# Taking the first and the last norm tile by tile, and loading the parameters behind the first x

### Which function is being tuned?

```python
def _layernorm(x, axis=-1, eps=1e-05):
    m = jnp.mean(x, axis=axis, keepdims=True)
    v = jnp.var(x, axis=axis, keepdims=True)
    return (x - m) / jnp.sqrt(v + eps)

# ffn: h = silu(x @ w_gate) * (x @ w_up); of each 4 neighbours keep the 2 of largest magnitude; h @ w_down
# mamba: xn = rmsnorm(x) * norm_w; skip = xn @ W_skip.T; u = silu(conv(xn @ W_in.T) + conv_b)
#        delta = softplus(u @ Wd1.T @ Wd2.T + bd2); A = -exp(A_log)
#        h_t = exp(delta_t * A) * h_(t-1) + delta_t * u_t * B_t; y_t = sum over n of h_t * C_t
#        (y + u * W_D) * silu(skip) @ W_out.T
x = x + 0.5 * ffn(_layernorm(x))
x = x + mamba(_layernorm(x))
x = x + 0.5 * ffn(_layernorm(x))
```

### What does the change do?

For the norms 0 and 23 (`plan.alone`) centring, squaring, the sum of squares and the scaling go tile by tile, each tile with its own semaphore step, and the high part of a tile begins when that tile is scaled. The three parameter loads (128 KB, 94 KB and 512 KB) are issued behind x of batch 0 and the first six raw weights. The wait for them on TensorE and VectorE, and on ScalarE the wait with the two passes that make -exp(A_log), stand at the start of the tick of the third norm (tick 50).

```diff
+        self.alone = (0, len(norms) - 1)
...
-            for dst, src in ((small[:], small_in), (wbc[:], wbc_in), (wd2[:], wd2_in)):
-                sp.dma_start(dst, src).then_inc(sem["params_loaded"], 16)
             load_x(0)
             for n in range(RAWS - 2):
                 load_raw(n)
+            for dst, src in ((small[:], small_in), (wbc[:], wbc_in), (wd2[:], wd2_in)):
+                sp.dma_start(dst, src).then_inc(sem["params_loaded"], 16)
...
             def sum_squares(key):
-                pe.wait_ge(sem["squares_ready"], key[1] + 1)
-                quarters(key, sq)
+                i = key[1]
+                if i not in plan.alone:
+                    pe.wait_ge(sem["squares_ready"], i + 1)
+                    quarters(key, sq)
+                    return
+                bank = side_bank(key)
+                for k in range(KD):
+                    if k < KD - 1:
+                        pe.wait_ge(sem["squared_tile"], tile_of(i, k))
+                    else:
+                        pe.wait_ge(sem["squares_ready"], i + 1)
+                    mm = nc.tensor.matmul(bank[2 * N * k:2 * N * (k + 1), :], ones[:], sq[:, k, :], start=True, stop=True)
+                    mm.then_inc(sem["quarter_ready" if k < KD - 1 else "side_ready"], 1)
...
-            pe.wait_ge(sem["params_loaded"], 16 * PARAMS)
             pe.wait_ge(sem["const_ready"], CONSTANTS)
             for tick in range(plan.ticks):
+                if tick == plan.norm_m[0]:
+                    pe.wait_ge(sem["params_loaded"], 16 * PARAMS)
...
             def input_high(i):
-                act.wait_ge(sem["scaled"], plan.norm_of[ORDER[i]] + 1)
+                norm = plan.norm_of[ORDER[i]]
+                if norm not in plan.alone:
+                    act.wait_ge(sem["scaled"], norm + 1)
...
                 for k in range(KD):
+                    if norm in plan.alone and k < KD - 1:
+                        act.wait_ge(sem["scaled_tile"], tile_of(norm, k))
+                    if norm in plan.alone and k == KD - 1:
+                        act.wait_ge(sem["scaled"], norm + 1)
...
             def squares(i):
+                if i in plan.alone:
+                    for k in range(KD):
+                        if k < KD - 1:
+                            act.wait_ge(sem["centred_tile"], tile_of(i, k))
+                        else:
+                            wait_read(act, ("mean", i))
+                        nc.scalar.activation(sq[:, k, :], zm[:, k, :],
+                                             ACT.Square).then_inc(sem["squared_tile" if k < KD - 1 else "squares_ready"], 1)
+                    return
...
+                if tick == plan.norm_m[0]:
+                    negative_a()
...
             def centre(key):
...
+                if key[1] in plan.alone:
+                    for k in range(KD):
+                        nc.vector.tensor_tensor(zm[:, k, :], x[:, k, :], bank_of(key)[:],
+                                                ALU.subtract).then_inc(sem["centred_tile"] if k < KD - 1 else read_of(key), 1)
+                    return
...
             def scale(i):
...
+                elif i in plan.alone:
+                    for k in range(KD):
+                        nc.vector.tensor_tensor(zm[:, k, :], zm[:, k, :], rs,
+                                                ALU.mult).then_inc(sem["scaled_tile" if k < KD - 1 else "scaled"], 1)
```

More of the change, by code:

```diff
@@ L325, in build @@
             "magnitude_ready", "compared",
-            "squares_ready", "quarter_ready", "root_ready", "scaled", "high_part_ready", "normed_ready",
+            "centred_tile", "squared_tile", "scaled_tile", "squares_ready", "quarter_ready", "root_ready", "scaled", "high_part_ready", "normed_ready",
             "decay_ready", "input_ready", "state_ready", "weighted_ready", "sum_ready",
@@ L356, in conv_of, with tile_of @@
             return cv[e % 2][:] if b else du[:, e, :]
+        def tile_of(i, k):
+            return (KD - 1) * plan.alone.index(i) + k + 1
         def split_of(tick):
@@ L920, in first_terms, with negative_a @@
                                          scale=small[:, C_WD + e:C_WD + e + 1]).then_inc(sem["first_term_ready"], 1)
-            act.wait_ge(sem["params_loaded"], 16 * PARAMS)
-            act.wait_ge(sem["const_ready"], CONSTANTS)
[L924 to L928, removed]
+            def negative_a():
+                act.wait_ge(sem["params_loaded"], 16 * PARAMS)
+                nc.scalar.activation(aneg[:], small[:, C_AL:C_AL + KE * N].rearrange("p (e n) -> p e n", n=N),
+                                     ACT.Exp).then_inc(sem["aneg_ready"], 1)
+                act.wait_ge(sem["aneg_ready"], 1)
+                nc.scalar.mul(aneg[:], aneg[:], -1.0).then_inc(sem["aneg_ready"], 1)
+                act.wait_ge(sem["aneg_ready"], 2)
+            act.wait_ge(sem["const_ready"], CONSTANTS)
             for n in range(AHEAD):
@@ L1127, in delta_times_u @@
                 nc.vector.tensor_tensor(du[:, es, :], delta[:, es, :], du[:, es, :], ALU.mult).then_inc(sem["du_ready"], 1)
-            dve.wait_ge(sem["params_loaded"], 16 * PARAMS)
             dve.wait_ge(sem["const_ready"], CONSTANTS)
@@ L1133, in _ @@
             for tick in range(plan.ticks):
+                if tick == plan.norm_m[0]:
+                    dve.wait_ge(sem["params_loaded"], 16 * PARAMS)
                 units = plan.units_at[tick]
```

### What does the profiler show before the change?

The page is one execution under the profiler, slowest core; times in us unless marked ns, Lnnn a source line. Parts: engine busy times, 40 slices in busy tenths (PEclk is TensorE's granted clock), DMA queues, the critical chain, the costliest instruction groups (busy, mean ns, idle before and its releaser), DMA issues. The chain is left out here.

```text
span 3693.9 us, 39886 instructions
## 1 busy us (share of the span) xinstructions
PE 3414.6 (92%) x11888; PEld 2107.1 (57%) x11888; DVE 3031.5 (82%) x3560; ACT 2020.0 (55%) x2723; POOL 2591.9 (70%) x2069
## 2 busy tenths in 40 slices
PE   7999999999999999899999999888988999888889
PEld 5665566556655665556655565546545565455455
DVE  4445898788889889898988899988989998899823
ACT  4325656557565674557555675656555665554321
POOL 0005786776887778787787788878988978989700
PEclk9999999999999999999999999999999999999999
DMA  8656466756656566466565575546646566455333
GB/s 330 213 172 196 148 212 208 224 162 208 212 172 216 178 213 224 145 202 205 188 206 176 188 227 186 183 158 213 221 123 210 172 210 206 163 164 183 115 111 100
DMA packets 247573, 696.52 MB, mean 189 GB/s; under 512 B 27632, under 2 KB 27888, under 8 KB 237680
## 3 DMA queue, kind: packets, MB, share of 16 engines
q1 hardware_dynamic: 173632, 559.72, 44.1%
q10 hardware_dynamic: 73728, 134.25, 13.9%
HBM read 619.94 MB, written 76.55 MB: 189 GB/s over the span
## 5 line engine op out<-in xcount | busy, mean ns | idle before, releaser
L1200 POOL TENSOR_TENSOR db<-du,Bb 128x512 f32<-128x512 f32 x1024 | 1319.0, 1288 | 795.6 <-DVE decay L1080 469.1
L1211 POOL TENSOR_TENSOR y<-y,pr 128x512 f32<-128x512 f32 x1024 | 1347.5, 1316 | 105.1 <-DVE pr L1090 104.2
L1080 DVE TENSOR_TENSOR_SCAN decay<-decay,db 128x512 f32<-128x512 f32 x1024 | 1251.7, 1222 | 153.1 <-ACT decay L770 141.8
L770 ACT ACTIVATE decay<-delta,aneg 128x512 f32<-128x512 f32 x1024 | 698.3, 689 | 1007.7 <-DVE pr L1090 1004.5
L585 PE MATMUL main<-zhi,wunit 128*128 128x512 f32 x2048 | 925.0, 452 | 133.0 <-ACT h L795 93.4
L648 PE MATMUL side<-h,wdown 128*128 128x512 f32 x2048 | 926.9, 597 | 9.4 <-DVE res_r L1065 3.3
L587 PE MATMUL main<-zhi,wunit 128*128 128x512 f32 x2048 | 826.2, 403 | 0.0
L586 PE MATMUL main<-zlo,wunit 128*128 128x512 f32 x2048 | 825.4, 403 | 0.0
L1090 DVE TENSOR_TENSOR pr<-decay,Cb 128x512 f32<-128x512 f32 x1024 | 701.6, 685 | 27.9
L648 PEld LDWEIGHTS side<-h,wdown 128*128 128x128 f32 x2048 | 388.7, 191 | 433.5 <-issue 402.9
L585 PEld LDWEIGHTS main<-zhi,wunit 128*128 128x128 f32 x2048 | 394.9, 193 | 334.1 <-ACT h L795 132.7
(11 more groups left out here) (88 smaller groups left out, 2711.4 us busy)
## 6 DMA issues: line engine op xcount, KB each, us to landing
wunit<-hl_dram SPq DMA_DIRECT2D x480, 512.0 KB, 4.1
wdown<-down_w_dram SPq DMA_DIRECT2D x256, 256.0 KB, 3.0
wmam<-mam_dram SPq DMA_DIRECT2D x128, 512.0 KB, 4.1
Bb<-bc_dram ACTq DMA_DIRECT2D x256, 256.0 KB, 4.2
Cb<-bc_dram ACTq DMA_DIRECT2D x256, 256.0 KB, 5.1
hl_dram<-wunit SPq DMA_DIRECT2D x32, 512.0 KB, 2.9
skip_dram<-skb SPq DMA_DIRECT2D x64, 256.0 KB, 4.3
delta<-skip_dram SPq DMA_DIRECT2D x16, 1024.0 KB, 7.5
```

The costliest lines, as they stand in the source:

```text
L770: nc.scalar.activation(decay[u % BANKS][:], delta[:, e, :], ACT.Exp, scale=aneg[:, e, n:n + 1]).then_inc(sem["decay_ready"], 1)
L1080: nc.vector.tensor_tensor_scan(decay[u % BANKS][:], decay[u % BANKS][:], db[u % RING][:], 0.0, ALU.mult, ALU.add).then_inc(sem["state_read ...
L1200: nc.gpsimd.tensor_tensor(db[u % RING][:], du[:, e, :], Bb[m % ROWS][:], ALU.mult).then_inc(sem["input_ready"], 1)
L1211: nc.gpsimd.tensor_tensor(y[:, e, :], y[:, e, :], pr[u % RING][:], ALU.add).then_inc(sem["sum_ready"], 1)
```

### How fast was the old version?

| | before |
|---|---|
| time, median of three | 3691.6 us |
| profiled execution, its own time | 3695.64 us |
| its span | 3693.9 us |
| busy share: PE, DVE, ACT, POOL | 92%, 82%, 55%, 70% |
| mean granted TensorE clock | 0.973 |
| 0 to 28.7 us: PE busy, DMA share | 7.98 us, 0.98 |
| 28.7 to 160 us: PE busy | 130.85 of 131.30 us |
| 3500 to 3540 us: PE busy, granted clock | 26.56 us, 0.79 |
| 3540 to 3694 us: PE busy | 148.11 of 154 us |
| first DMA issue; last constant begun | 0.80 us; 3.50 us |
| first matmul of the first product | 28.72 us |
| first matmul of the last FFN | 3530.91 us |

### What was expected?

TensorE, working almost all the span without a break, was taken as the bound. Start 2.8, squares 5.0 and scaling 0.8, less 0.3 for exponentials, gave 8.3 us off 3691.6: 3683.3 us, range 3680 to 3688.

### What happened to the run time?

Change in run time: -0.18%.

| | before | after |
|---|---|---|
| median of twelve runs each | 3691.16 us (3686.53 to 3696.71) | 3685.93 us (3678.42 to 3692.0) |
| ratio | | 0.9982, 95% interval 0.9974 to 0.999 |
| profiled execution: time, span | 3695.64, 3693.9 us | 3686.04, 3684.3 us |
| busy share PE, DVE, ACT, POOL | 92, 82, 55, 70% | 93, 82, 55, 70% |
| first matmul of the first product | 28.72 us | 24.65 us |

The change makes the kernel 0.18% faster: 6.6 us by the ratio (0.0018 x 3691), with an interval of 3.7 to 9.6 us, and 5.2 us by the medians. The forecast's largest chance was on faster by over 0.2%, and 0.2% lies inside that interval.

The account below looks back on a forecast made before the run.

Parts of the forecast that it names:

- The start: First norm: batch 0's x, issued first instead of fourth, lands near 5.3 us, its sum having started at 8.20; gain 2.8 us.
- ScalarE's two splits of raw weights still fit beside the sum of x: Start of the kernel: the ACT engine's two raw splits still fit beside the sum, within the 2.8 us gain.
- The squares: First and last norm: centring, squaring and quarter sums by tiles take 3.8 us instead of 6.3; gain 2.5 us each, 5.0 together.
- the price of one quarter: Both norms' sums of squares: one quarter sum 0.6 us after the last tile's square, where the quarter sums took 2.06.
- The scaling: Both norms: 2.5 us instead of 2.29 + 0.03 + 0.64 before zlo can start; gain 0.4 us each, 0.8 together.
- The moved exponentials: Third norm, where ScalarE had idled 10.39 us: two 0.3 us passes and table loads mostly fit; cost 0 to 1 us, 0.3 taken.
- That gains carry fully to the end: Behind both norms: the last chain has TensorE waiting in every step, and behind the first norm TensorE is 99.7% busy.
- The forecast's rival: Start's 5.7 us given back through queue or third norm's table loads, last norm's 2.9 against overheads: 3692 us; slower given 0.03.

### Why the direction and the size were nearly right, and which steps were not

The measured cause: the changed kernel starts its first product 4.07 us sooner (24.65 us instead of 28.72), and its last norm needs 12.96 us from centring to the first matmul instead of 15.68, 2.72 less. That is 6.8 us at the two first matmuls. In the profiles 4.3 of them reach the second norm and the end, as the matmuls behind them begin more slowly. Twelve timed runs on each side give 6.6 us (3.7 to 9.6), which holds both figures. The forecast was 8.3 us, 3683.3 us; the median was 3685.93, inside the range of 3680 to 3688. The likeliest class was given as faster by over 0.2%, and 0.18% lies just short of it, with the bound inside the interval.

The way to the gain was foreseen: x sooner, and a shorter chain in both norms. That the size came out near is in part luck. Start and squares were taken 4.0 us too large together; 1.8 us that nobody had counted came from the spread of the variance, 0.7 from the scaling and from exponentials that cost nothing; and 2.4 us went to slow first matmuls.

- **The start, forecast 2.8 us, measured 1.34.** The step that failed was that ScalarE's two splits of raw weights still fit beside the sum of x. x did land 2.5 us sooner. But the exponentials that were moved away had brought ScalarE's first table load with them, at 4.86 us, long before the weights. Now the load came with the first split, when its weights had landed (6.60 us), and load and splits ended at 9.04, behind the sum. With a two-column copy on ScalarE put ahead of the first split, the load came at 0.81 us and the centring 1.08 us sooner still. The Trainium skill, in ScalarE: Activation LUTs, section Step-by-step: what each stage is for, says that the compiler places the load right before the activation that needs it. Its section What ACT_TABLE_LOAD costs gives the load about 1283 ns and, with a drain, 2.66 us in all. Here the load took 1.28 us and the split began 0.01 us behind it (7.89), so that no drain shows.
- **The squares, forecast 2.5 us for each norm, measured 1.24 and 1.23.** The step that failed was the price of one quarter, 0.6 us. The matmuls of the four quarters run side by side, so that one quarter alone takes as long as all four: 1.93 us at the clock's lower level (the last quarter began at 14.88 us, behind the last square, and ended at 16.80). When TensorE waited for all squares and did the four quarters at once, the copy of the sums started 5.35 us behind centring instead of 5.14. So nearly all of the gain is the overlap of centring and squaring. The Trainium skill, in TensorE: Matmul & The Clock Gate, section Part 3: Packing small matmuls, says that small matmuls placed in different tiles of the array run concurrently; the trace agrees, with the eight records of four quarters, 1.06 us each, in 1.93.
- **A term that was missed, 0.9 us for each norm.** In the changed kernel's profile the clock had risen when TensorE spread the variance: 1.10 us instead of 2.04, hidden behind ScalarE's table load. In the last norm this goes with the tile-wise sums, which spread TensorE's work over 2.8 to 3.7 us: 1.10 us in all five profiles with them, 2.04 to 2.06 in all three without. In the first norm it was luck of this profile: with the parameters loaded in front, and again with the table load early, the same spread behind the same tile-wise sums took 2.05 and 2.04 us, and the norm 13.87 and 13.88.
- **The scaling, forecast 0.4 us each, measured 0.58.** The step was right and its size short: VectorE does issue four scalings before the first low part, and the first low part no longer waits for a high part.
- **The moved exponentials, forecast a cost of 0.3 us, measured none.** They filled a gap that still has 8.48 us of idle time, and the third norm came 3.04 us sooner, the second 3.03.
- **That gains carry fully to the end** did not hold in this pair of profiles. TensorE begins both FFNs out of idle time, at the lower clock level, and 7 matmuls were slow in the profile of before and 13 or so in that after. That cost 1.04 us at the start and 1.4 us at the end. At the start it need not be the change's doing: a kernel whose start was that of before had 13 or so slow ones too and was 1.03 us later at the second norm. At the end a part of it may be: from its first matmul to the end the last FFN took 163.0 and 163.2 us in the two profiles with the last norm in whole passes, and 163.3 to 164.4 in the five with it by tiles and no matmuls added. With matmuls without use in the gaps of both norms the clock stayed at its upper level, no product began slowly, and the kernel gained 10.0 us (5.2 to 15.1) over the one before; that this is more than the 6.6 us without them is not shown.

The forecast's rival, that the start's gain is given back because the queue brings the weights no sooner or because the table loads delay the third norm, didn't show: the second norm came 3.03 us sooner and the third 3.04.

The 5.3 us that the profile of the changed kernel gains between the second and the last norm are not needed to explain the timed result. Whether a part of them belongs to the change stays open. That stretch took 3376.0 to 3377.3 us in three profiles with the loads in front, and 3369.9 to 3373.1 in four with them behind, but 3377.3 in a fifth; and cut in two, either part overlaps between the groups. What the profiles save before the second norm and behind the last one can be set beside the timed gain. With the loads behind it is 4.3, 0.3 and 10.2 us beside 6.6, 3.0 and 10.0 timed (the change; the order of the loads alone; matmuls added). With them in front it is 3.3 and 2.2 beside 2.2 and 2.2 (both norms by tiles; the last alone). Each timed gain is good to 3 to 5 us, so an effect of some 2 us of the order of the loads is not excluded.

### What carries over to other kernels?

Before a pass is split into tiles, look at whether its instructions already run side by side: eight matmuls in 1.93 us whose single records are 1.06 us long leave no quarter to save, and the gain is only in the serial passes ahead of it. When an instruction is moved off a head, ask what it had loaded or warmed in passing, as its successor now pays for that. A stretch in which TensorE waits costs twice, in the wait and in slow matmuls behind it (here 6 to 14 of them, 0.19 us each). A single profile per kernel can't tell a change of 5 us in 3690 from what the middle of the kernel does by itself: compare stretch by stretch.

### What was not expected of the hardware?

- The granted clock reads 1.00 in the first 31 us of the kernel before, while its matmuls of 512 columns start 0.43 us apart until 31.4 us and 0.235 afterwards. At the head of this trace the pace of the matmuls tells the level, not the column:

```profile
28.70:31.50 2.80, 2.78 (x7) 2.22 (x8) 2.28 (x4) 1.23 (x3) 0.00 (x0) 1.00 0.71 285
31.50:34.50 3.00, 3.00 (x14) 2.43 (x13) 0.61 (x2) 1.26 (x3) 0.00 (x0) 1.00 0.83 291
```

  Seven matmuls in 2.8 us in the first window, fourteen in 3.0 us in the second, with the same figure for the clock.
- Matmuls whose results nobody reads, put into the gaps of the engine that bounds the kernel, did not slow it: with both norms by tiles and 16 matmuls added the ratio to the kernel before was 0.9973 (0.9959 to 0.9986), without them 0.9982 (0.9974 to 0.999). In the profile no matmul of the two products behind them was slow.
- The same program differs by 13.6 us between timed runs (3678.42 to 3692.0), twice what the change brings.
